# Value mixing in row tiles of 32 partitions, projection in row tiles of 64, and an interaction by three products of a, a + b and b - a

## The chip, the cores and the metric

The kernel runs on one core of a Trainium2 chip. The metric is the device time of one execution in microseconds. A core has TensorE (PE in the profile, PEld for its weight loads), VectorE (DVE), ScalarE (ACT), GpSimd (POOL) and SyncE (SP, which here only issues loads). Work is handed from engine to engine by semaphores that the kernel counts by hand.

## The reference, cut to what matters

For each of 512 batch rows there are N = 4 nodes with a real and an imaginary part of D = 512 numbers. They go through an attention among the 4 nodes with 8 heads of 64, an output projection, a complex product per node (the interaction), and a superposition:

```python
w = jax.nn.softmax(mag, axis=-1)                       # (b, head, 4, 4)
out_r = jnp.einsum('bhnm,bhmd->bhnd', w, vr)...        # value mixing
out_i = jnp.einsum('bhnm,bhmd->bhnd', w, vi)...
attn_r = out_r @ Wo_r.T + bo_r                         # projection
attn_i = out_i @ Wo_i.T + bo_i
R = einsum('bnd,ned->bne', attn_r, int_Wr) - einsum('bnd,ned->bne', attn_i, int_Wi)
I = einsum('bnd,ned->bne', attn_r, int_Wi) + einsum('bnd,ned->bne', attn_i, int_Wr)
phase = jnp.arctan2(Ii * Rj - Ri * Ij, Ri * Rj + Ii * Ij)
f = jnp.cos(phase) * strength[..., None]
sup_r = jnp.einsum('bijd,bjd->bd', f, R)
sup_i = jnp.einsum('bijd,bjd->bd', f, I)
```

After that come a norm, a complex measurement, a layer norm and a GELU. Everything in this part is float32.

## The kernel before

The batch is done in two halves of 256 rows (h = 0, 1). One hand-written list, `timeline()`, gives the steps, and every engine walks the same list and does its own part of each step; there is no scheduler. PSUM has 8 banks of 128 x 512, used in turn in the order of the tiles: `begin(key)` makes TensorE wait until the tile that had the bank 8 tiles ago has been read, and `full(eng, key)` lets another engine wait for a finished tile. Weights come through a ring of 3 slots that SyncE fills. A half runs encoder output (nodes), keys, queries and scores by head pair, the softmax, the values (`value`), and then:

- `mix` (L613 to L628 on TensorE). For a half there are G = 8 groups of 32 batch rows. A value tile `V[:, g, c, ...]` has (32 rows x 4 nodes) = 128 partitions. ScalarE evicts the real values and VectorE the imaginary ones (L1027). The softmax weights are spread over a block-diagonal 128 x 128 array `PR` by a product with the mask `msk`, by VectorE (L1066) for odd and by GpSimd (L1288) for even groups, in time with the steps. A step `("mix", h, gp)` takes 2 groups; each of its 4 tiles (one per head pair c) is 4 matmuls of 128 rows, 128 columns of weights and 128 columns of data. The result has real and imaginary parts of a head pair in alternating halves of the partitions, so each tile is evicted in 4 pieces of 64 x 256, by ScalarE (L809, even c) or VectorE (L1078, odd c).
- `attn_out` (L630 to L643). Two row blocks `np_`; for each of 4 output blocks `et` a real and an imaginary tile, each 4 matmuls with 128 rows and 512 columns. ScalarE evicts the real tile into `A[:, 0]` (L815), VectorE the imaginary one into `A[:, 1]` (L1086), and GpSimd makes `A[:, 2]` = a + b from both (L1309).
- `inter` (L645 to L665). Steps (et, np_), 8 in a half, each 3 tiles q of 8 matmuls with 256 columns: q = 0 is Wr a, q = 1 is Wi b, q = 2 is (Wr + Wi)(a + b). The weight sum `dw` is made by GpSimd (L1252) from the ring two steps ahead. ScalarE copies q = 0 to `sq` and q = 1 to R (L835); VectorE then does I = sq + R (L1098), R = sq - R (L1100) and I = q2 - I (L1102).
- `cosines` and `super` of block et - 1 stand between the `inter` steps of block et: a VectorE chain (L1113 to L1160 and L400 to L409) with three ScalarE operations in it. Those of the last block of a half stand behind the next half's nodes, or at the end.

The logical fp32 matmul shows as two MATMUL and two LDWEIGHTS records in the trace: L627 is written 128 times and has 256 of each.

`score` (L579) is the one place that packs the array today: it uses 4 column tiles of 32 columns, written as

```python
for j in range(NJ):
    at = (gs * NJ + g) * P + j * N * TB
    mm = pe.matmul(out_[j * N * TB:(j + 1) * N * TB, g, x, :], K[c % 2][:, x, at:at + N * TB],
                   Q[:, c % 2, x, :, at:at + N * TB], start=True, stop=True)
```

Of the kernel before, what the change touches and what calls it, by code (L numbers as in the profile page):

```python
# [41 lines left out]
P = 128  # L42
B, IN, HID, D, N, OUT, H = 512, 256, 256, 512, 4, 512, 8
HALVES = 2
# [20 lines left out]
def timeline():  # L65
    steps = [("enc",), ("encT",)]
    for h in range(HALVES):
# [20 lines left out]
        steps += [("mix", h, gp) for gp in range(G // 2)]  # L88
# [12 lines left out]
def tiles_of(step):  # L101
# [20 lines left out]
    if s == "mix":  # L122
        return [(("mix", *a, c), "mix_by_dve" if c % 2 else "mix_by_act", 4) for c in range(C)]
    if s == "attn_out":
        return [(("attn_out", *a, et, ri), "ai_ready" if ri else "ar_ready", 1) for et in range(KD) for ri in range(2)]
    if s == "inter":
        return [(("inter", *a, 0), "rr_ready", 1), (("inter", *a, 1), "rr_ready", 1), (("inter", *a, 2), "i_ready", 1)]
# [32 lines left out]
def build(nc, out, xT, w1, w2r, w2i, wqk, wvr, wvi, wor, woi, wint, mr, mi, wp, cols, rows, ident, mask, strength):  # L160
# [43 lines left out]
    for st in steps:  # L204
        if st[0] == "inter" or st == ("meas", 0):
            for op in range(2 if st[0] == "meas" else 1):
                unit_at[(st, op)] = len(units)
                tile = ("meas", 1, op, 2) if st[0] == "meas" else (*st, 2)
                units.append((st, op, number[tile]))

    with ExitStack() as ctx:
# [26 lines left out]
        msk = sb("msk", [P, 32 + TB])  # L238
# [10 lines left out]
        A = X[:].rearrange("p (r k n b) -> p r k n b", r=3, k=KD, n=N)  # L249
# [5 lines left out]
        MX = Y[:].rearrange("p (r c q) -> p r c q", r=2, c=C)  # L255

        def A_rows(r, k, rh):

            return A[:, r, k, :, rh * P:(rh + 1) * P].rearrange("p n (g b) -> p n g b", g=4)
# [5 lines left out]
        PR = t(32, 4096).rearrange("p (u q b) -> p u q b", u=4, q=32)  # L265
# [47 lines left out]
        for name, k in (("b2r", 16), ("b2i", 16), ("bqr", 4), ("bqi", 4), ("bkr", 4), ("bki", 4), ("bvr", 4),  # L313
                        ("bvi", 4), ("bor", 4), ("boi", 4), ("gr", 2), ("ber", 2), ("gi", 2), ("bei", 2)):
            bcol[name] = at
            at += k
# [116 lines left out]
        def _(sp):  # L433
# [7 lines left out]
                   "Wv": lambda r: (wvr, wvi)[r], "Wo": lambda r: (wor, woi)[r],  # L441
# [19 lines left out]
        def _(pe):  # L461
# [50 lines left out]
            for st in steps:  # L512
# [101 lines left out]
                if s == "mix":  # L614
                    h, gp = a

                    read_of(pe, ("value", h, 0, 2 * gp + 1))
                    read_of(pe, ("value", h, 1, 2 * gp + 1))
                    pe.wait_ge(sem("prob_by_pool"), h * G // 2 + gp + 1)
                    pe.wait_ge(sem("prob_by_dve"), h * G // 2 + gp + 1)  # L620
                    for c in range(C):
                        key = ("mix", h, gp, c)
                        begin(key)
                        for x in range(2):
                            for g in range(2):
                                gg = 2 * gp + g
                                mm = pe.matmul(bank(key)[:, (2 * x + g) * P:(2 * x + g + 1) * P],  # L627
                                               V[:, gg, c, x * P:(x + 1) * P],  # L628
                                               PR[:, gg % 4, (2 * c + x) * 4:(2 * c + x) * 4 + 4, :], start=True, stop=True)
                        mm.then_inc(sem("tile_full"), 1)  # L630
                if s == "attn_out":
                    h, np_ = a

                    read_of(pe, ("mix", h, 2 * np_ + 1, C - 2))
                    read_of(pe, ("mix", h, 2 * np_ + 1, C - 1))
                    for et in range(KD):
                        for r in range(2):
                            key = ("attn_out", h, np_, et, r)
                            begin(key)
                            w = weights(("attn_out", h, 0), ("Wo", r)).rearrange("p (k f) -> p k f", k=KD)  # L640
                            for k in range(C):
                                mm = pe.matmul(bank(key), w[:, k, et * P:(et + 1) * P], MX[:, r, k, np_ * 512:(np_ + 1) * 512],  # L642
                                               start=k == 0, stop=k == C - 1)  # L643
                            mm.then_inc(sem("tile_full"), 1)
                if s == "inter":  # L645
# [6 lines left out]
                    for q in range(3):  # L652
                        key = ("inter", h, et, np_, q)
                        begin(key)
                        if q == 2:

                            pe.wait_ge(sem("dw_ready"), unit_at[(st, 0)] + 1)
                            if et == 0:
                                pe.wait_ge(sem("asum_ready"), h * 8 + 8)
                        for n in range(2):  # L660
                            for k in range(KD):
                                lhs = w[:, n, q, k, :] if q < 2 else unit(st, 0).rearrange("p (n k e) -> p n k e", n=2, k=KD)[:, n, k, :]
                                rhs = A[:, q, k, 2 * np_ + n, :]
# [35 lines left out]
        def _(act):  # L699
# [3 lines left out]
            for st in steps:  # L703
# [68 lines left out]
                if s == "score":  # L772
                    h, c = a
                    if h and c == 0:

                        act.wait_ge(sem("r_ready"), 2 * KD * h)
# [8 lines left out]
                if s == "value" and a[1] == 0:  # L785
# [6 lines left out]
                    dst = V[:, g].rearrange("p c (u f) -> p c u f", u=4)[:, :, 0:4:3, :]  # L792
# [8 lines left out]
                if s == "mix":  # L801
                    h, gp = a
                    for c in range(0, C, 2):
                        key = ("mix", h, gp, c)
                        full(act, key)
                        for x, lo, r in ((0, 0, 0), (0, 64, 1), (1, 0, 1), (1, 64, 0)):
                            src = bank(key)[lo:lo + 64, x * 256:(x + 1) * 256]
# [604 lines left out]
```

## Time and profile before

| | us |
|---|---|
| median of 3 runs (lowest, highest) | 867.07 (866.41, 868.32) |
| the profiled execution | 864.99 |
| its span in the profile | 863.2 |
| PE busy in the span | 740.4 (86%) |
| DVE busy | 500.3 (58%) |
| ACT busy | 261.9 (30%) |
| POOL busy | 198.5 (23%) |

The profile describes one execution. PE, DVE, ACT and POOL busy times are sums of their instructions, without waits. 1.8 us of the execution lie outside the span. The "chain" follows the work that ended last back through whatever released it.

### The profile page before, as it was taken

How to read it: one execution, taken by the hardware profiler on the slowest of the kernel's cores; microseconds unless marked ns; L12 is line 12 of the kernel's file. 1: busy time of each engine (PE TensorE's matmuls, PEld its weight loads, DVE VectorE, ACT ScalarE, POOL GpSimd, SP SyncE). 2: the span in 40 equal slices, each digit the busy share in tenths (PEclk: the TensorE clock that was granted, in tenths of full speed). 3: DMA queues.
4: the chain of work that ended last, by engine and by line, in shares of the span. 5: the costliest groups of instructions: out<-in, count | busy, mean ns of one | idle time of the engine just before them, and what ended most of it. 6: DMA issues, size and time to landing. Idle time of an engine off the chain costs nothing.

```text
span 863.2 us, 9710 instructions
## 1 busy us (share of the span) xinstructions
PE 740.4 (86%) x4024; PEld 573.3 (66%) x4024; DVE 500.3 (58%) x663; ACT 261.9 (30%) x405; POOL 198.5 (23%) x120
## 2 busy tenths in 40 slices
PE   4999999998999999733998999989999999752582
PEld 3878888787446888622786887876448888542441
DVE  4334434228211299999699343246112599999977
ACT  1554455406101222131517545225101311021133
POOL 0031333311133221002002435102213233104042
PEclk9899999999999999965899999999999999876787
DMA  5241111100302223301301112003003223100001
GB/s 212 93 152 49 50 50 49 50 1 2 97 1 98 98 98 104 122 18 50 146 1 49 53 47 99 1 1 98 0 1 147 97 99 101 46 1 0 2 36 49
DMA packets 8875, 53.17 MB, mean 62 GB/s; under 512 B 1152, under 2 KB 1280, under 8 KB 3328
## 3 DMA queue, kind: packets, MB, share of 16 engines
q1 hardware_dynamic: 6912, 46.00, 15.0%
q0 software_dynamic: 1200, 4.98, 1.8%
q10 hardware_dynamic: 720, 1.57, 0.5%
q8 instruction: 32, 0.52, 0.2%
q14 instruction: 11, 0.09, 0.0%
HBM read 51.50 MB, written 1.05 MB: 61 GB/s over the span
## 4 chain that ended last, share of the span: by engine, by line
PE 54%; DVE 32%; ACT 6%; issue 4%; POOL 3%; DMA 1%; POOLq 0%; DVEq 0%; ACTq 0%
PE bank L474 25%; PE bank L642 13%; PE bank L664 7%; PE bank L546 5%; ACT Y L809 3%; DVE T L1127 2%; DVE T L405 2%; DVE T L400 2%; DVE T L1139 2%; DVE T L1132 2%; DVE T L1125 2%; DVE T L1138 2%; DVE T L1158 2%; DVE T L407 2%; DVE T L1133 1%
## 5 line engine op out<-in xcount | busy, mean ns | idle before, releaser
L664 PE MATMUL bank<-X,ring 128*128 128x256 f32 x512 | 113.3, 379 | 2.1 <-DVE X L1086 2.1
L642 PE MATMUL bank<-Y,ring 128*128 128x512 f32 x256 | 110.2, 592 | 0.0
L664 PEld LDWEIGHTS bank<-X,ring 128*128 128x128 f32 x512 | 97.1, 190 | 16.8 <-issue 3.7
L546 PE MATMUL bank<-hT,ring 128*128 128x256 f32 x256 | 65.1, 419 | 33.4 <-DVE T L1102 17.6
L642 PEld LDWEIGHTS bank<-Y,ring 128*128 128x128 f32 x256 | 48.5, 190 | 60.3 <-issue 59.8
L474 PE MATMUL bank<-Y_split,X_split 128*128 128x512 f32 x256 | 81.2, 396 | 3.7 <-DVE X_split L977 3.7
L546 PEld LDWEIGHTS bank<-hT,ring 128*128 128x128 f32 x256 | 53.6, 212 | 44.7 <-issue 22.8
L474 PE MATMUL bank<-X_split 128*128 128x512 f32 x192 | 75.3, 392 | 0.0
L1252 POOL TENSOR_TENSOR dw<-ring 128x1024 f32<-128x1024 f32 x18 | 49.0, 2723 | 97.8 <-DMA ring<-in_wint 78.0
L1009 DVE TENSOR_SCALAR T<-bank,col 64x512 f32<-64x512 f32 x64 | 48.0, 750 | 39.8 <-PE bank L474 38.1
L1266 POOL TENSOR_TENSOR X_split<-ring,X_split 128x1024 fp32r<-128x1024 f32 x12 | 29.8, 2503 | 157.4 <-ACT X_split L712 157.4
L1086 DVE TENSOR_SCALAR X<-bank,col 128x512 f32<-128x512 f32 x16 | 12.0, 750 | 91.1 <-PE bank L642 91.1
L474 PEld LDWEIGHTS bank<-Y_split,X_split 128*128 128x128 f32 x256 | 48.8, 190 | 14.8 <-DVE X_split L977 4.5
L664 PE MATMUL bank<-X,dw 128*128 128x256 f32 x256 | 57.9, 379 | 0.0
L664 PEld LDWEIGHTS bank<-X,dw 128*128 128x128 f32 x256 | 48.6, 190 | 6.6
L809 ACT ACTIVATE Y<-bank,col 64x256 f32<-64x256 f32 x64 | 30.0, 468 | 53.4 <-PE bank L627 51.9
L474 PE MATMUL bank<-Y_split,T_split 128*128 128x512 f32 x128 | 41.2, 399 | 3.4 <-ACT T L771 3.4
L977 DVE SCALAR_TENSOR_TENSOR X_split<-bank,col,Y_split 128x256 fp32r<-128x256 f32 x64 | 26.8, 476 | 25.6 <-ACT Y_split L737 25.6
L474 PEld LDWEIGHTS bank<-X_split 128*128 128x128 f32 x192 | 36.5, 190 | 7.6
L474 PE MATMUL bank<-Y_split,dw_split 128*128 128x512 f32 x128 | 40.2, 391 | 0.0
L474 PE MATMUL bank<-X_split,Y_split 128*128 128x512 f32 x128 | 40.1, 395 | 0.0
L1309 POOL TENSOR_TENSOR X<-X 128x512 f32<-128x512 f32 x16 | 20.2, 1261 | 86.3 <-DVE X L1086 86.3
(181 smaller groups left out, 1247.2 us busy)
## 6 DMA issues: line engine op xcount, KB each, us to landing
ring<-in_wint SPq DMA_DIRECT2D x16, 1024.0 KB, 4.7
ring<-in_wqk SPq DMA_DIRECT2D x8, 1024.0 KB, 4.8
ring<-in_w2r SPq DMA_DIRECT2D x4, 1024.0 KB, 6.0
ring<-in_w2i SPq DMA_DIRECT2D x4, 1024.0 KB, 5.2
T<-in_strength POOLq DMA_DIRECT2D x2, 2048.0 KB, 10.6
ring<-in_wvr SPq DMA_DIRECT2D x2, 1024.0 KB, 4.8
ring<-in_wvi SPq DMA_DIRECT2D x2, 1024.0 KB, 4.8
ring<-in_wor SPq DMA_DIRECT2D x2, 1024.0 KB, 4.9
```

The lines of the kernel that those rows point to most:

```text
L400: return eng.tensor_tensor(dst[:, k:N] if up else dst[:, 0:N - k], cc[:, o:o + N - k, :], s_ij, ALU.mult)
L405: eng.tensor_tensor(z, RI2[h][et][:, r], Wt[:], ALU.mult).then_inc(sem(name), 1)
L474: mm = pe.matmul(dst, lhs[x], rhs[y], start=start and n == 0, stop=stop and n == 2)
L546: mm = pe.matmul(bank(key)[:, d * HB:(d + 1) * HB], w[:, k, n % 2, d0:d0 + P], hT[:, e, k, h * HB:(h + 1) * HB], start=k == 0, stop=k == K ...
L642: mm = pe.matmul(bank(key), w[:, k, et * P:(et + 1) * P], MX[:, r, k, np_ * 512:(np_ + 1) * 512], start=k == 0, stop=k == C - 1)
L664: mm = pe.matmul(bank(key)[:, n * HB:(n + 1) * HB], lhs, rhs, start=k == 0, stop=k == KD - 1)
L809: act.activation(dst, src, ACT.Identity, bias=bias("bvi" if r else "bvr", c, lo, lo + 64)).then_inc(sem("mix_by_act"), 1)
L977: dve.scalar_tensor_tensor(S_node[1][:, e, 2 * dp + d, n], bank(key)[:, d * HB:(d + 1) * HB].rearrange("p (g b) -> p g b", g=G * NJ), bias ...
L1009: dve.tensor_scalar(dst, x, bb, None, ALU.add).then_inc(sem("qk_by_dve"), 1)
L1252: pool.tensor_tensor(d, part[0], part[1], ALU.add).then_inc(sem("dw_ready"), 1)
L1266: pool.tensor_tensor(split_ring[n % SPLITS][:, 1], split_source(n), split_ring[n % SPLITS][:, 0], ALU.subtract).then_inc(sem("w_lo_ready"), 1)
L1309: pool.tensor_tensor(A[:, 2, et, :, bb], A[:, 0, et, :, bb], A[:, 1, et, :, bb], ALU.add).then_inc(sem("asum_ready"), 1)
```

## The change

- The batch rows of a half are put in another order on the host (`xT`), so that each 32-partition strip j of a value tile holds 8 rows b of 4 nodes. The softmax weights need only an 8 x 8 mask per strip; one VectorE instruction of 128 x 2048 makes all of `PR` at `turn_back`, and the spreading in `mix` is gone from VectorE and GpSimd.
- `mix` goes by head pair c. For each of 2 heads x and 8 groups g it does 4 matmuls, one per strip j: 32 rows, 128 weight columns (real and imaginary part of one head side by side), 32 data columns, each strip into its own bank. That is 256 matmuls in a half where there were 64. A tile is evicted in 2 pieces of 128 x 256 (strips 0 and 2 by ScalarE, 1 and 3 by VectorE).
- In `attn_out` real parts lie on partitions 0 to 63 and imaginary ones on 64 to 127. Each matmul uses 64 rows, the real and the imaginary product alternate, and both tiles of a pair end together: 128 matmuls of 128 x 512 in a half where there were 64. It begins when all of `mix` has been evicted (it was: the first half of it). VectorE makes b + a and b - a from the PSUM tile and ScalarE's a, with two instructions; GpSimd's sum is gone.
- `inter` computes q = 0: (Wr + Wi) a, q = 1: Wi (a + b), q = 2: Wr (b - a), so that R = q0 - q1 and I = q0 + q2. ScalarE copies q0 only; VectorE does one instruction for R and one for I, each with a PSUM operand. The weight sum is wanted by the first tile of a step, not by the last.

```diff
@@ TensorE
 if s == "mix":
-    h, gp = a
...
-    for c in range(C):
-        key = ("mix", h, gp, c)
-        begin(key)
-        for x in range(2):
-            for g in range(2):
-                gg = 2 * gp + g
-                mm = pe.matmul(bank(key)[:, (2 * x + g) * P:(2 * x + g + 1) * P],
-                               V[:, gg, c, x * P:(x + 1) * P],
-                               PR[:, gg % 4, (2 * c + x) * 4:(2 * c + x) * 4 + 4, :], start=True, stop=True)
-        mm.then_inc(sem("tile_full"), 1)
+    h, c = a
...
+    for j in range(NJ):
+        begin(("mix", h, c, j))
+    for x in range(2):
+        for g in range(G):
+            for j in range(NJ):
+                rows_ = slice(j * P // NJ, (j + 1) * P // NJ)
+                out_ = bank(("mix", h, c, j))[:, x * HB:(x + 1) * HB].rearrange("p (n g b) -> p n g b", n=N, g=G)[:, :, g, :]
+                mm = pe.matmul(out_, V[rows_, g, c, x * P:(x + 1) * P], PR[rows_, c, g, x * N:(x + 1) * N, :],
+                               start=True, stop=True)
 if s == "attn_out":
-    read_of(pe, ("mix", h, 2 * np_ + 1, C - 2))
-    read_of(pe, ("mix", h, 2 * np_ + 1, C - 1))
+    read_of(pe, ("mix", h, C - 1, NJ - 2))
+    read_of(pe, ("mix", h, C - 1, NJ - 1))
...
+        for c in range(C):
...
+            for x in range(2):
+                for r in range(2):
+                    rows_ = slice(r * 64, (r + 1) * 64)
+                    mm = pe.matmul(bank(("attn_out", h, np_, et, r)), w[rows_, c % 2, x, et * P:(et + 1) * P],
+                                   MX[rows_, x, c, np_ * 512:(np_ + 1) * 512],
+                                   start=c == 0 and x == 0, stop=c == C - 1 and x == 1)
 if s == "inter":
-                        if q == 2:
+                        if q == 0:
                             pe.wait_ge(sem("dw_ready"), unit_at[(st, 0)] + 1)
-                            if et == 0:
-                                pe.wait_ge(sem("asum_ready"), h * 8 + 8)
...
-                                rhs = A[:, q, k, 2 * np_ + n, :]
+                                rhs = A[:, q, k, :].rearrange("p (j n f) -> p n j f", j=NJ, n=N)[:, 2 * np_ + n]
@@ VectorE
 if s == "turn_back":
+    dve.tensor_tensor(PR.rearrange("p c g y b -> p (c g y) b"), sm[6].unsqueeze(2).to_broadcast([P, 256, TB]),
+                      msk[:].unsqueeze(1).to_broadcast([P, 256, TB]), ALU.mult).then_inc(sem("prob_ready"), 1)
 if s == "attn_out":
-        dve.tensor_scalar(A_rows(1, et, np_), bank(key).rearrange("p (g n b) -> p n g b", g=4, n=N),
-                          bias("boi", et), None, ALU.add).then_inc(sem("ai_ready"), 1)
+        dve.wait_ge(sem("ar_ready"), (h * 2 + np_) * KD + et + 1)
+        dve.scalar_tensor_tensor(A_rows(1, et, np_), src, bias("boi", et), A_rows(0, et, np_), ALU.add, ALU.add).then_inc(sem("ai_ready"), 1)
+        dve.scalar_tensor_tensor(A_rows(2, et, np_), src, bias("boi", et), A_rows(0, et, np_), ALU.add, ALU.subtract).then_inc(sem("ai_ready"), 1)
 if s == "inter":
-                    dve.wait_ge(sem("rr_ready"), 2 * i + 2)
-                    dve.tensor_tensor(I, sq[:, i % 2, :].rearrange("p (n b) -> p n b", n=2), R, ALU.add).then_inc(sem("rr_ii_ready"), 1)
-                    dve.wait_ge(sem("rr_ii_ready"), i + 1)
-                    dve.tensor_tensor(R, sq[:, i % 2, :].rearrange("p (n b) -> p n b", n=2), R, ALU.subtract).then_inc(sem("r_ready"), 1)
+                    dve.wait_ge(sem("common_ready"), i + 1)
+                    full(dve, ("inter", h, et, np_, 1))
+                    dve.tensor_tensor(R, common, psR, ALU.subtract).then_inc(sem("r_ready"), 1)
                     full(dve, ("inter", h, et, np_, 2))
-                    dve.tensor_tensor(I, bank(("inter", h, et, np_, 2)).rearrange("p (n b) -> p n b", n=2), I, ALU.subtract).then_inc(sem("i_ready"), 1)
+                    dve.tensor_tensor(I, common, psI, ALU.add).then_inc(sem("i_ready"), 1)
```

On TensorE, where `mix` of the first half ends and `attn_out` begins, the kernel before has this (a bank number is the PSUM tile; x4 are four matmuls in a row into it):

```order
L627 MATMUL bank7<-T 128x128 x4
L627 MATMUL bank0<-T 128x128 x4
L627 MATMUL bank1<-T 128x128 x4
L642 MATMUL bank2<-Y,ring 128x512 x4
L642 MATMUL bank3<-Y,ring 128x512 x4
L642 MATMUL bank4<-Y,ring 128x512 x4
```

and the changed one has this, first a piece inside `mix`, then the beginning of `attn_out`:

```order
L627 MATMUL bank2<-T 128x4x8
L627 MATMUL bank3<-T 128x4x8
L627 MATMUL bank4<-T 128x4x8
L627 MATMUL bank5<-T 128x4x8
L627 MATMUL bank2<-T 128x4x8
...
L644 MATMUL bank2<-Y,ring 128x512
L644 MATMUL bank3<-Y,ring 128x512
L644 MATMUL bank2<-Y,ring 128x512
L644 MATMUL bank3<-Y,ring 128x512
```

What moved: neighbours in the queue now go to different banks and different row strips, four in `mix` and two in `attn_out`, and there are four times and twice as many of them.

On VectorE, in the second half's `inter` step (1, 1), between the last `cosines` and the first `super` instruction of block 0, before:

```order
L1139 TENSOR_TENSOR T<-T 128x1536
L1098 TENSOR_TENSOR Y<-sq,Y 128x512
L1100 TENSOR_TENSOR Y<-sq,Y 128x512
L1102 TENSOR_TENSOR Y<-bank,Y 128x512
L400 TENSOR_TENSOR T<-T 128x768
```

and now (L1085 and L1087 are the instructions of R and I, L1124 and L399 the old L1139 and L400):

```order
L1124 TENSOR_TENSOR T<-T 128x1536
L1085 TENSOR_TENSOR Y<-sq,bank 128x512
L1087 TENSOR_TENSOR Y<-sq,bank 128x512
L399 TENSOR_TENSOR T<-T 128x768
```

What moved: one of three VectorE instructions of every `inter` step is gone, the two left both read PSUM, and nothing else in the row changed its place.

## Rows read from the trace of the kernel before

**Rows 1.** The page's 40 slices: busy tenths, and the granted clock in tenths

```profile
PE   4999999998999999733998999989999999752582
DVE  4334434228211299999699343246112599999977
PEclk9899999999999999965899999999999999876787
```

**Rows 2.** The chain that ended last, both halves: start us, us, what

```profile
177.00 19.11 PE bank L474 x84
...
215.06 54.95 PE bank L642 x128
271.04 31.33 PE bank L664 x144
303.01 1.23 DVE T L1113
...
555.38 19.11 PE bank L474 x84
...
593.54 54.95 PE bank L642 x128
649.52 31.33 PE bank L664 x144
681.49 1.23 DVE T L1113
```

**Rows 3.** Timeline of the first half's `mix`: start us, us, engine, line, operation, operands, count, idle before

```profile
196.13 0.69 DVE L1027 COPY T<-bank 128x512 f32<-128x512 f32 x1 [2.03 <-PE bank L474]
196.74 2.35 DVE L1066 TENSOR_TENSOR T<-T,msk 128x1024 f32<-128x1024 f32 x2
...
198.21 7.38 PE L627 MATMUL bank<-T 128*128 128x128 f32 x64 [2.12 <-DVE T L1066]
199.38 11.84 ACT L809 ACTIVATE Y<-bank,col 64x256 f32<-64x256 f32 x24 [24.69 <-PE bank L627]
```

**Rows 4.** Groups of TensorE: rows*columns of weights, shapes, count | busy us, mean ns

```profile
L642 PE MATMUL bank<-Y,ring 128*128 128x512 f32 x256 | 110.2, 592 | 0.0
L627 PE MATMUL bank<-T 128*128 128x128 f32 x256 | 30.0, 277 | 8.0 <-DVE T L1066 4.3 <-ACT Y L809 3.7
L579 PE MATMUL bank<-T 128*32 128x64 f32 x1024 | 16.0, 220 | 0.0
...
L627 PEld LDWEIGHTS bank<-T 128*128 128x128 f32 x256 | 29.0, 192 | 9.5 <-issue 9.5
L579 PEld LDWEIGHTS bank<-T 128*32 128x32 f32 x1024 | 14.7, 110 | 2.5 <-issue 2.5
```

**Rows 5.** Groups of VectorE and ScalarE that read PSUM: count | busy us, mean ns

```profile
L1078 DVE TENSOR_SCALAR Y<-bank,col 64x256 f32<-64x256 f32 x64 | 30.9, 483 | 4.4 <-PE bank L627 2.5
L1210 DVE SCALAR_TENSOR_TENSOR T<-bank,rnorm,T 128x512 f32<-128x512 f32 x4 | 3.0, 747 | 0.1
...
L815 ACT ACTIVATE X<-bank,col 128x512 f32<-128x512 f32 x16 | 11.0, 687 | 90.9 <-PE bank L642 90.9
```

**Rows 6.** Timeline of VectorE, the second half's `inter` step (1, 1)

```profile
701.07 0.69 DVE L1098 TENSOR_TENSOR Y<-sq,Y 128x512 f32<-128x512 f32 x1
701.80 0.69 DVE L1100 TENSOR_TENSOR Y<-sq,Y 128x512 f32<-128x512 f32 x1
702.41 0.68 DVE L1102 TENSOR_TENSOR Y<-bank,Y 128x512 f32<-128x512 f32 x1
703.01 3.69 DVE L400 TENSOR_TENSOR T<-T 128x768 f32<-128x768 f32 x6
```

**Rows 7.** Two stretches: us, busy us (instructions) of PE, PEld, DVE, ACT, POOL, granted clock, DMA

```profile
681.00:740.00 59.00, 55.09 (x256) 48.15 (x254) 57.12 (x50) 10.48 (x14) 17.52 (x6) 1.00 0.31 107
740.00:818.00 78.00, 44.24 (x152) 35.09 (x152) 75.72 (x81) 12.87 (x13) 11.91 (x6) 0.72 0.00 0
```

**Rows 8.** Timeline of GpSimd, the second and third weight sum of the first half

```profile
274.96 4.84 POOL L1252 TENSOR_TENSOR dw<-ring 128x1024 f32<-128x1024 f32 x2 [2.77 <-DMA ring<-in_wint]
```

More of the change, by code:

```diff
@@ L87, in timeline @@
         steps += [("value", h, 1, g) for g in range(1, G)]
-        steps += [("mix", h, gp) for gp in range(G // 2)]
+        steps += [("mix", h, c) for c in range(C)]
         steps += [("attn_out", h, 0), ("attn_out", h, 1)]
@@ L122, in tiles_of @@
     if s == "mix":
-        return [(("mix", *a, c), "mix_by_dve" if c % 2 else "mix_by_act", 4) for c in range(C)]
+        return [(("mix", *a, j), "mix_by_dve" if j % 2 else "mix_by_act", 2) for j in range(NJ)]
     if s == "attn_out":
-        return [(("attn_out", *a, et, ri), "ai_ready" if ri else "ar_ready", 1) for et in range(KD) for ri in range(2)]
+        return [(("attn_out", *a, et, ri), "ai_ready" if ri else "ar_ready", 1 + ri) for et in range(KD) for ri in range(2)]
     if s == "inter":
-        return [(("inter", *a, 0), "rr_ready", 1), (("inter", *a, 1), "rr_ready", 1), (("inter", *a, 2), "i_ready", 1)]
+        return [(("inter", *a, 0), "common_ready", 1), (("inter", *a, 1), "r_ready", 1), (("inter", *a, 2), "i_ready", 1)]
     if s == "norm":
@@ L157, in loads_of, with build @@
     return []
-def build(nc, out, xT, w1, w2r, w2i, wqk, wvr, wvi, wor, woi, wint, mr, mi, wp, cols, rows, ident, mask, strength):
+def build(nc, out, xT, w1, w2r, w2i, wqk, wvr, wvi, wo, wint, mr, mi, wp, cols, rows, ident, mask, strength):
     steps = timeline()
@@ new lines, in _ @@
+                    if c == 0:
+                        read_of(pe, ("value", h, 0, G - 1))
+                        read_of(pe, ("value", h, 1, G - 1))
+                        pe.wait_ge(sem("prob_ready"), h + 1)
+                    for j in range(NJ):
[7 more added lines that the diff above has]
+                                               start=True, stop=True)
+                                if x == 1 and g == G - 1:
+                                    mm.then_inc(sem("tile_full"), 1)
@@ L631, in _ @@
                 if s == "attn_out":
                     h, np_ = a
-                    read_of(pe, ("mix", h, 2 * np_ + 1, C - 2))
-                    read_of(pe, ("mix", h, 2 * np_ + 1, C - 1))
+                    read_of(pe, ("mix", h, C - 1, NJ - 2))
+                    read_of(pe, ("mix", h, C - 1, NJ - 1))
                     for et in range(KD):
                         for r in range(2):
[L638 to L644, printed above, removed]
+                            begin(("attn_out", h, np_, et, r))
+                        for c in range(C):
+                            w = weights(("attn_out", h, 0), ("Wo", c // 2)).rearrange("p (c x f) -> p c x f", c=2, x=2)
+                            for x in range(2):
[4 more added lines that the diff above has]
+                                                   start=c == 0 and x == 0, stop=c == C - 1 and x == 1)
+                                    if c == C - 1 and x == 1:
+                                        mm.then_inc(sem("tile_full"), 1)
@@ L1302, in _ @@
                     h, np_ = a
-                    for et in range(KD):
-                        i = (h * 2 + np_) * KD + et + 1
-                        pool.wait_ge(sem("ar_ready"), i)
-                        pool.wait_ge(sem("ai_ready"), i)
-                        bb = slice(np_ * P, (np_ + 1) * P)
-                        pool.tensor_tensor(A[:, 2, et, :, bb], A[:, 0, et, :, bb], A[:, 1, et, :, bb], ALU.add).then_inc(sem("asum_ready"), 1)
                     if np_ == 0:
@@ L1398 @@
         "ident": np.eye(P, dtype=np.float32),
[L1399 to L1400 removed]
+        "mask": np.tile(np.eye(TB, dtype=np.float32), (P // TB, 1)),
         "strength": np.asarray(r_strength).reshape(B, 16).T[None],
```

121 lines of the change are left out of this document (43 added, 78 removed).

## The prediction

> **What bounds the kernel now.** I read the 40 slices first, then the chain, then the timeline around `mix` and inside `inter`. The slices [rows 1] show TensorE full up to slice 16 (about 360 us) while VectorE is at 2 to 4 tenths, and then a stretch with VectorE at 9 and TensorE sinking; the second half repeats it. The chain [rows 2] says the same in order: values to 196.11 (177.00 + 19.11), `attn_out` from 215.06 to 270.01, `inter` from 271.04, and with the third `inter` step VectorE takes over at 303.01. In the second half the marks are 574.49, 593.54, 648.49, 649.52 and 681.49. So three stretches matter: (1) from the last value matmul to the first of `attn_out`, 18.95 us and 19.05 us; (2) the seam between `attn_out` and `inter`, 1.03 us each time; (3) the VectorE chain after 303 and after 681, where every VectorE instruction counts at full price: 57.12 of 59 us and 75.72 of 78 us busy [rows 7].
>
> **Stretch 1, `mix`, now.** TensorE needs 7.38 us for 64 records, 0.115 us each, so a half's 128 records are some 14.7 us of work; the rest is waiting [rows 3]. It starts 2.1 us late because VectorE evicts the last value tile (0.69) and then spreads two groups (2.35) [rows 3]. Then ScalarE evicts without a gap, 24 pieces in 11.84 us, and banks come free at its pace [rows 3].
>
> **Stretch 1, changed.** What goes: the spreading. The one mask instruction has 2048 elements, twice the 1024 of L1066, so 2 x 1.18 = 2.4 us, once, behind the first imaginary value tile. VectorE waits 2.03 us between value tiles there [rows 3], so the 0.4 us left over delay one eviction while the other banks cover it: nothing on the path. Uncovered it would cost 2.4 us a half. TensorE then starts 0.69 + 0.1 = 0.8 us after the last value matmul.
>
> TensorE's own time is the open question, since the trace has no row tile. There are 512 records in a half. A record now streams only 32 columns, but still loads 128 columns of weights. What a load costs: 192 ns for 128 columns and 110 ns for 32 [rows 4], so 82 ns for 96 columns, about 0.11 us for 128, as long as the whole 0.115 us record of today. So the loads set the pace and the narrower data gains nothing. Bounds: if the loads of four strips go on at once, a record costs 0.115/4 = 0.029 us and a half 14.7 us; if one at a time, 0.115 and 58.9 us. The nearest rows are those of `score`: four column tiles, where 1024 records of 64 columns were busy 16.0 us, 0.0156 each, against 0.0575 for 64 columns at the pace of `mix` (0.115 for 128): 3.7 at once. Their loads too: 14.7 us for 1024, 0.0144 each, where a 32-column load by the slope above is 0.027: at least 1.9 at once [rows 4]. I take four at once, because the products at 3.7 are measured and the row strips read other partitions, as the column tiles do not; a gain below 14.7 us is excluded by the load.
>
> The end: a pair's last tiles finish together, and `attn_out` now waits for all of them. VectorE has 4 pieces of 0.483 us and a little issue time, 2.0 us; ScalarE 4 of 0.493 (11.84/24) [rows 3, 5]. With 0.2 us of latency that is 2.2 us. Evictions of earlier pairs hide behind the next pair's 3.7 us. Sum: 0.8 + 14.7 + 2.2 = 17.7 us against 18.95 and 19.05, a **gain of 1.3 us a half**, 2.6 together.
>
> The Trainium skill ("TensorE: Matmul & The Clock Gate", Part 3: Packing small matmuls — row/col tiling) gives a measured speed-up of 3.07 for four row tiles with 512 columns, not 4. By it a record would be 0.0375 us, a half 19.2 us, and the whole sum below would turn from a gain of 6.9 us to a loss of about 2. The trace shows 3.7 for column tiles and nothing for rows; it is rival 3.
>
> **`attn_out`.** A half had 128 records in 54.95 us, 0.43 each. It will have 256 of the same 512 columns with 64 rows. If the real and the imaginary product always overlap, 54.95 us stay; if never, 109.9. Loads (0.11) hide under 0.43. Again `score` is the nearest row and I take full overlap: 0. Evictions: ScalarE 0.69 and two VectorE instructions of 0.747 per pair [rows 5], 2.2 us in a pair's 6.9 us, hidden.
>
> **Stretch 2, the seam.** `inter` waits for the last b + a and b - a: latency 0.2, ScalarE 0.687, hand-over 0.1, twice 0.747, hand-over 0.1, together 2.6 us instead of 1.03 [rows 2, 5]: a **loss of 1.5 us a half**, 3.0 together. GpSimd's additions fall away; nobody on the path waited for them. The weight sum is now wanted at the start of a step instead of two thirds in. The ring slots for the second and third step come free at the end of `attn_out`, 270.01, and both sums are ready at 279.80 [rows 8], while the second step starts at 271.04 + 10.44 = 281.5 (a third of 31.33, [rows 2]). Later sums have two steps, 20.9 us, for one load and one sum. So this wait stays hidden by 1.7 us at its tightest; if the cover were gone, each us missing would cost a us.
>
> **Stretch 3, `inter` on VectorE.** Today a step holds VectorE from 701.07 to 703.01, 1.94 us; the instruction that reads PSUM takes 0.60 from start to next start, the pair ahead of it 0.73 and 0.61 [rows 6]. Two PSUM readers will take 1.21. That is 0.73 us less a step. The first three steps of a half are hidden behind TensorE, which sets the start of the chain as before (31.33 us after `inter` begins plus one instruction). The five from (1, 1) to (3, 1) lie inside the chain, in either half: 5 x 0.73 = 3.65 us, a **gain of 7.3 us** in all. ScalarE's missing copy is worth nothing. What is late next is still VectorE: TensorE's eight steps of 10.44 us end 83.5 us after `inter` begins, at 733 in the second half, while VectorE is busy without a break to 818 [rows 7]. R and I now both empty banks on VectorE, and TensorE may run less far ahead: hidden for the same reason.
>
> **Sum:** -2.6 + 3.0 - 7.3 = -6.9 us. Against the profiled execution, 864.99, that is 858.1; the median of before lies 2.1 us above that execution, so I forecast **860.2** us, 0.8% faster. If the small terms err by a microsecond or two each it lies between 853 and 864.5. About 0.2%, 1.7 us, is what a measurement of this kernel can tell from no change.
>
> **Rivals.**
> 1. *Only two loads at once* (what the load rows prove, [rows 4]). A record is 0.0575, a half's `mix` 29.4 us instead of 14.7: +29.4 in all, less 6.9, so 889.6. This is the mechanism for the other side: it decides from a record of 0.0354 us on, where 1024 records eat the 6.9 us. For it: no row shows more than 1.9 loads at once. Against: that figure is a busy sum limited by the 64 data columns beside it. 0.08.
> 2. *One load at a time.* 58.9 us a half, +88.4: about 949. Against it stand the load rows. 0.08.
> 3. *Packing at three instead of four.* A record is 0.038, a half 19.6, +9.8 in all: 870. Latency between the two records of one fp32 product, or between strips, would do it. 0.09.
> 4. *The pairs in `attn_out` don't overlap.* +109.9: 970. `score` speaks against it. 0.05.
> 5. *The clock falls in `mix`.* It was granted in full through `mix` and fell to its lower level in slices 17 and 18, where TensorE was busy only 3 tenths [rows 1]. Each strip now streams little between loads. At 1.2 GHz `mix` takes 14.7 us more a half and a first piece of `attn_out` some 3 more: +35, 895. 0.06.
> 6. *The change on VectorE brings nothing*: PSUM readers or GpSimd beside them are slower by what is saved. Then 867.5. 0.06.
>
> **How the numbers follow.** The forecast has 0.58. Forecast, rivals 6, 3 and 1 hold 0.81, so the range is 853 to 892. Faster: 0.58 and a little of rival 6, 0.59. Within 0.2%: 0.10, from 6 and the near part of 3. Slower: the rest, 0.31.
>
> **What the changed profile would show.** Right: `mix` has 1024 records busy about 29 us, TensorE starts it 0.8 us after the values and `attn_out` some 17.7 us after them; `attn_out` lasts 55 us a half with 512 records; the seam is 2.6 us; VectorE's `inter` step takes 1.2 us; the chain leaves TensorE at the third `inter` step again. Wrong: weight loads of `mix` in file (records 0.06 or 0.11 apart), `attn_out` near 110 us, the granted clock at half in `mix`, TensorE waiting for the weight sum, or a VectorE step still near 1.9 us.

## The result and the profile after

| | before | changed |
|---|---|---|
| median (lowest, highest) us | 866.74 (866.28, 868.32) | 881.84 (877.44, 882.0) |
| the profiled execution, its span | 864.99, 863.2 | 881.68, 879.8 |

The kernel before has one more run here than in the table ahead of the prediction. The medians lie 15.1 us apart, where the changed kernel was forecast to be 6.9 us faster. The ratio is 1.0159, 95% interval 1.0124 to 1.0193, so it is slower, by less than 2%. The time lies in the range given; the sign is wrong.

The page's slices of the changed kernel, next to [rows 1]:

```profile
PE   4999999999998999943998999999998999774582
...
PEclk9999999996799999976899999985999999887787
```

TensorE is as full as before, but the granted clock has two new notches: 6 and 7 in slices 9 and 10, 8 and 5 in slices 26 and 27 (counted from 0, as the prediction counts them). In [rows 1] it stands at 9 in all four. The chain puts them in the code (compare [rows 2]: start us, us, what):

```profile
178.55 19.07 PE bank L473 x84
198.46 23.79 PE bank L627 x509
222.27 1.58 ACT Y L809 x4
224.10 58.07 PE bank L644 x256
284.56 32.96 PE bank L666 x144
...
564.62 19.07 PE bank L473 x84
584.52 24.12 PE bank L627 x509
...
610.49 57.73 PE bank L644 x256
670.61 31.33 PE bank L666 x144
```

`mix` is 24 us, `attn_out` 58. The stretches show why (us, busy us and instructions of PE, PEld, DVE, ACT, POOL, then granted clock, DMA share and GB/s):

```profile
198.40:202.20 3.80, 3.75 (x136) 3.78 (x136) 0.00 (x0) 0.00 (x0) 0.00 (x0) 1.00 0.02 4
202.20:208.60 6.40, 6.40 (x135) 6.40 (x132) 1.66 (x4) 1.57 (x4) 0.00 (x0) 0.53 0.01 3
208.60:222.30 13.70, 13.70 (x259) 13.59 (x256) 3.32 (x8) 3.16 (x9) 0.00 (x0) 0.50 0.01 2
224.10:230.10 6.00, 6.00 (x16) 2.77 (x18) 0.00 (x0) 0.00 (x0) 2.34 (x1) 0.52 0.87 266
230.10:282.20 52.10, 52.03 (x244) 24.37 (x240) 9.86 (x14) 4.86 (x8) 0.00 (x0) 1.00 0.03 10
284.60:287.90 3.30, 3.30 (x8) 2.64 (x9) 0.00 (x0) 0.00 (x0) 0.79 (x1) 0.51 1.00 422
588.20:608.60 20.40, 20.40 (x388) 20.38 (x384) 4.98 (x12) 4.70 (x12) 0.00 (x0) 0.50 0.01 2
```

The reader is to see three things. The first head pair, at full clock, took 3.8 us for its 128 records (the window's edge takes in a few of the next). From 202.2 us the clock is at its lower level, 1.2 GHz, and a pair takes 6.4 us and more. And TensorE did not pause while it was so: 20.40 of 20.40 us busy. The clock came back at 230, 6 us into `attn_out`. The second half repeats this.

TensorE's groups, next to [rows 4] (weights' rows*columns, shapes, count, busy us, mean ns):

```profile
L644 PE MATMUL bank<-Y,ring 64*128 64x512 f32 x512 | 115.7, 612 | 3.5 <-ACT Y L809 3.5
...
L627 PE MATMUL bank<-T 32*128 32x32 f32 x1024 | 48.1, 362 | 1.7 <-issue 1.7
...
L627 PEld LDWEIGHTS bank<-T 32*128 32x128 f32 x1024 | 47.9, 290 | 2.5 <-issue 2.5
```

Products and loads of `mix` are busy for the same 48 us where 29 were expected. VectorE's `inter` step, next to [rows 6]:

```profile
722.18 0.69 DVE L1085 TENSOR_TENSOR Y<-sq,bank 128x512 f32<-128x512 f32 x1
722.78 0.68 DVE L1087 TENSOR_TENSOR Y<-sq,bank 128x512 f32<-128x512 f32 x1
723.38 3.70 DVE L399 TENSOR_TENSOR T<-T 128x768 f32<-128x768 f32 x6
```

It takes 1.20 us from 722.18 to 723.38.

**Where the 16.6 us between the spans come from**, from the chains of both: the values end 1.51 us later (197.62 against 196.11; the clock also fell for 3.4 us at 55.8 in this execution). From there to `attn_out`, 26.48 and 26.80 us instead of 18.95 and 19.05: +7.53 and +7.75. `attn_out` +3.12 and +2.78. The seams, 2.39 us each, +1.36 and +1.36. `inter` at the lower clock after the first seam, +1.63. VectorE's chain, -5.65 and -4.55. That is +16.8; the other -0.2 is spread over the stretches between these.

Theory at this point: rival 5, the clock falls because each product of `mix` streams 32 columns between loads of 128. Its rivals: row tiles themselves bring the clock down, by whatever their activity is; or row tiles run slower than thought and the clock is a by-product.

### The profile page after: what moved, and what is told of

It is laid out like the page before. It is cut to its first block, busy times and chain, and to the rows that moved or that the text cites. A ratio compares the mean times of both kernels' runs of the same rounds, so it can differ in the third digit from the quotient of the medians.

```text
span 879.8 us, 11635 instructions
## 1 busy us (share of the span) xinstructions
PE 765.7 (87%) x5048; PEld 600.9 (68%) x5048; DVE 472.8 (54%) x625; ACT 235.6 (27%) x357; POOL 160.1 (18%) x96
## 3 DMA queue, kind: packets, MB, share of 16 engines
q10 hardware_dynamic: 720, 1.57, 0.5%
## 4 chain that ended last, share of the span: by engine, by line
PE 58%; DVE 30%; ACT 4%; issue 4%; POOL 3%; DMA 1%; POOLq 0%; DVEq 0%; ACTq 0%
PE bank L473 25%; PE bank L644 13%; PE bank L666 7%; PE bank L627 5%; PE bank L545 5%; DVE T L1112 2%; DVE T L404 2%; DVE T L399 2%; DVE T L1124 2%; DVE T L1110 2%; DVE T L1123 2%; DVE T L1117 2%; DVE T L1143 2%; DVE T L406 1%; DVE T L1118 1%
## 5 line engine op out<-in xcount | busy, mean ns | idle before, releaser
L644 PE MATMUL bank<-Y,ring 64*128 64x512 f32 x512 | 115.7, 612 | 3.5 <-ACT Y L809 3.5
L644 PEld LDWEIGHTS bank<-Y,ring 64*128 64x128 f32 x512 | 54.4, 195 | 63.5 <-issue 59.7
L545 PE MATMUL bank<-hT,ring 128*128 128x256 f32 x256 | 62.2, 407 | 29.3 <-DVE T L1085 17.5
L1237 POOL TENSOR_TENSOR dw<-ring 128x1024 f32<-128x1024 f32 x18 | 46.6, 2592 | 219.9 <-DMA ring<-in_wint 200.9
L1070 DVE SCALAR_TENSOR_TENSOR X<-bank,col,X 128x512 f32<-128x512 f32 x16 | 12.0, 750 | 97.8 <-ACT X L816 97.8
L627 PEld LDWEIGHTS bank<-T 32*128 32x128 f32 x1024 | 47.9, 290 | 2.5 <-issue 2.5
L627 PE MATMUL bank<-T 32*128 32x32 f32 x1024 | 48.1, 362 | 1.7 <-issue 1.7
```

Of the source, the lines that this page charges most:

```text
L545: mm = pe.matmul(bank(key)[:, d * HB:(d + 1) * HB], w[:, k, n % 2, d0:d0 + P], hT[:, e, k, h * HB:(h + 1) * HB], start=k == 0, stop=k == K ...
L627: mm = pe.matmul(out_, V[rows_, g, c, x * P:(x + 1) * P], PR[rows_, c, g, x * N:(x + 1) * N, :], start=True, stop=True)
L644: mm = pe.matmul(bank(("attn_out", h, np_, et, r)), w[rows_, c % 2, x, et * P:(et + 1) * P], MX[rows_, x, c, np_ * 512:(np_ + 1) * 512], s ...
L1237: pool.tensor_tensor(d, part[0], part[1], ALU.add).then_inc(sem("dw_ready"), 1)
```

## Experiments

The kernel before ran beside each of them on the same chip: 865.91 us for experiments 1 to 4, 865.80 for 5 to 7, 866.27 for 8. "Wide" names the second kernel below.

**1. The new interaction alone**, `mix` and `attn_out` left in products of 128 rows.

```diff
 # kernel before, with only these of the change
 if s == "inter":
-    lhs = w[:, n, q, k, :] if q < 2 else unit(st, 0)...
+    lhs = w[:, n, 2 - q, k, :] if q else unit(st, 0)...
...
 if s == "attn_out":
-    dve.tensor_scalar(A_rows(1, et, np_), bank(key)..., bias("boi", et), None, ALU.add)...
+    dve.scalar_tensor_tensor(A_rows(1, et, np_), src, bias("boi", et), A_rows(0, et, np_), ALU.add, ALU.add)...
+    dve.scalar_tensor_tensor(A_rows(2, et, np_), src, bias("boi", et), A_rows(0, et, np_), ALU.add, ALU.subtract)...
```

> The kernel before with only the new interaction (products with a, a + b, b - a) and the evictions that it needs; mix and attn_out stay in full 128-row products. If the loss of the changed kernel comes from the row-tiled mix alone, this part keeps its gain: VectorE saves 5 x 0.73 us a half plus what less contention gives (the changed kernel's chain was 5.6 and 4.5 us shorter), the seam costs 1.4 us a half: 867 - 10 + 3 = about 860, with mix at 19 us, attn_out at 55 us and the granted clock at 1.0 in both. Rival: the new interaction is itself no gain (its VectorE instructions only look short because TensorE runs late), then 866 to 869.

Measured: 854.96 us (853.2 to 856.41), ratio 0.9871 [0.9851, 0.989]. Its chain:

```profile
215.04 54.94 PE bank L642 x128
271.63 31.33 PE bank L662 x144
```

The time is 5 us below the 860 expected. The seam is 1.65 us, 0.6 more than before and not 1.4: in full products the real tile ends half a pair ahead of the imaginary one, and ScalarE's part is done by then. VectorE's chain is 7.7 and 4.6 us shorter than before, where 5.6 and 4.5 were expected (where the 7.7 come from stands below, under VectorE). So the interaction gains 11 us by itself, and all of the loss, and more, lies in `mix` and `attn_out`.

**2. Row tiles with wide data.** Each product of `mix` streams up to four groups' columns. Surplus columns land in places that later products overwrite, so the result is the same.

```diff
 for g in range(G):
     for j in range(NJ):
-        out_ = bank(("mix", h, c, j))[...][:, :, g, :]
-        mm = pe.matmul(out_, V[rows_, g, c, ...], PR[rows_, c, g, x * N:(x + 1) * N, :],
+        e = min(g + 4, G)
+        out_ = bank(("mix", h, c, j))[...][:, g:e]
+        mm = pe.matmul(out_, V[rows_, g, c, ...], PR[rows_, c, g:e, x * N:(x + 1) * N, :],
```

> The changed kernel, but every mix product streams the softmax columns of up to four groups (128, at the end 96, 64, 32 columns) instead of one (32), with the same weights; the columns too many fall on places of the bank that their own product writes later, so the result stays the same. Clock theory: a record costs its 128-column load (0.029 us in four strips at the full clock, 0.053 at the lower one), the wider data are free, TensorE keeps the full clock, mix takes about 15 us a half instead of 23.9, attn_out 55 instead of 58: 881.8 - 2 x 9 - 2 x 3 - 1.6 = about 856 to 859. Rival (the strips themselves are slow once all engines work: banks, evictions, the array's own overlap): 3.3 times the columns make it no faster, 882 or more.

Measured: 855.53 us (853.78 to 859.81), ratio 0.9885 [0.9853, 0.9917]. Chain, and the stretches of `mix` and `attn_out`:

```profile
196.24 14.50 PE bank L628 x512
212.53 55.22 PE bank L645 x256
270.14 31.33 PE bank L667 x144
```

```profile
196.20:210.80 14.60, 14.49 (x512) 14.41 (x512) 5.01 (x13) 4.79 (x13) 0.00 (x0) 1.00 0.02 4
212.50:267.70 55.20, 55.17 (x256) 28.40 (x256) 9.88 (x14) 4.81 (x7) 2.36 (x1) 1.00 0.13 39
```

More work took less time: 14.50 us instead of 23.8 to 24.1, at a granted clock of 1.00. The row tiles are innocent. At full clock 512 records in 14.50 us are 0.0283 us each, four times as fast as the 0.115 of [rows 3], and the pairs of `attn_out` overlap fully. The Trainium skill ("TensorE: Matmul & The Clock Gate", Part 3) has 3.07 for four row tiles of 512 columns; for these, whose pace is their loads, the trace shows 4.1, and it decides.

**3. Half as wide.** The same edit with `e = min(g + 2, G)`, 64 columns.

> The same with up to two groups (64 columns). Clock theory: somewhere between; either the clock still falls (about 880) or it stays (about 857), and the time goes with the granted clock in mix, not with the number of columns. Rival (strips are slow by themselves): slightly above 882.

Measured: 859.43 us (858.16 to 861.89), ratio 0.9928 [0.9904, 0.9952]. `mix` was 14.50 us in both halves here too, at a granted clock of 1.00. The medians of this and the wide kernel lie 3.9 us apart, their profiled executions 5.2. In the latter the difference is three short falls of the clock elsewhere, 1.6 to 1.7 us each: one between 55 and 60 us, one in the second half's `inter`, and this one at the start of its `attn_out`:

```profile
585.00:588.30 3.30, 1.51 (x20) 0.98 (x16) 1.66 (x4) 1.57 (x4) 2.57 (x2) 1.00 0.16 38
588.30:591.70 3.40, 3.40 (x10) 1.61 (x8) 0.00 (x0) 0.00 (x0) 0.97 (x1) 0.50 1.02 324
```

**4. Narrow data without row tiles.** The kernel before, each product of `mix` streaming 32 of its 128 columns; three quarters of the value mixing are left out.

```diff
-mm = pe.matmul(bank(key)[:, (2 * x + g) * P:(2 * x + g + 1) * P],
+mm = pe.matmul(bank(key)[:, (2 * x + g) * P:(2 * x + g) * P + 32],
                V[:, gg, c, x * P:(x + 1) * P],
-               PR[:, gg % 4, (2 * c + x) * 4:(2 * c + x) * 4 + 4, :], start=True, stop=True)
+               PR[:, gg % 4, (2 * c + x) * 4, :], start=True, stop=True)
```

> The kernel before with each mix product streaming 32 columns instead of 128 (three quarters of the value mixing are left out), still 128 rows and no row tiles; number of products, loads, evictions and waits as before. If few data columns between loads are what brings the clock down, it falls in mix here too: 64 records take about 13 us instead of 7.4, the first part of attn_out is slow, 875 to 885. If the row tiles bring it down, the clock stays at 1.0 and the time is 865 to 868. In both cases a record at the full clock stays near 0.115 us if the load sets the pace, and falls to about 0.05 us or less if it doesn't.

Measured: 887.47 us, one execution, with three quarters less to compute in `mix`. The chain and the stretches:

```profile
197.80 27.09 PE bank L627 x128
224.89 57.11 PE bank L642 x128
```

```profile
197.80:224.90 27.10, 27.10 (x129) 27.10 (x130) 16.85 (x31) 14.72 (x32) 3.82 (x2) 0.51 0.00 1
224.90:229.00 4.10, 4.10 (x5) 1.62 (x6) 1.93 (x4) 0.27 (x1) 1.36 (x1) 0.51 0.36 116
588.30:613.50 25.20, 25.20 (x129) 25.20 (x130) 16.86 (x31) 14.67 (x32) 3.82 (x2) 0.55 0.00 1
588.30:590.80 2.50, 2.50 (x23) 2.50 (x23) 1.36 (x3) 1.36 (x3) 0.00 (x0) 0.99 0.00 0
```

The time lies 2.5 us above the 875 to 885 expected. The fall of the clock is here without any row tile, and it reaches 4 us into `attn_out`. Experiments 2 and 4 together show the cause: narrow data behind wide loads, not the tiling. The pause of 2.1 us ahead of `mix` is no rival: the kernel before has it too ([rows 3]) and kept the full clock ([rows 1]), and where a fall did follow it, in experiment 7, the clock was back after 3.4 us. The last line has what the second half did before the clock fell: 23 records in 2.50 us, 0.109 each, where products of 128 columns took 0.115. So at full clock the load does set the pace, and narrow data gains nothing. Why the clock falls under it stays open; the runs show only that it does.

**5. The strips in file.** The changed kernel with j as the outer loop and g as the inner one, so that eight products in a row use the same 32 partitions.

```diff
-for g in range(G):
-    for j in range(NJ):
+for j in range(NJ):
+    for g in range(G):
```

> The changed kernel with the order of value mixing turned round: the strip j is the outer loop and the group g the inner one, so eight matmuls in a row use the same 32 partitions, and only the neighbours at a change of strip use different ones. Nothing else differs. If the four-fold overlap of the loads comes from neighbours in the queue lying in different row strips, a record now costs a whole load, about 0.11 us: 512 records are 56 us at least in a half where the first pair of the changed kernel went at 0.029, and with the clock at its lower level more; the chain would show 56 to 80 us for a half's mixing and the time would be 950 us or more. If 32-row loads are short by themselves (a quarter of a 128-row load) whatever their order, mixing takes the 24 us of the changed kernel and the time is 878 to 884.

Measured: 989.38 us, one execution. `mix` took 82.6 and 80.4 us:

```profile
195.90:278.50 82.60, 82.59 (x512) 82.50 (x512) 6.13 (x14) 6.72 (x16) 0.00 (x0) 0.51 0.00 1
637.10:641.00 3.90, 3.84 (x42) 3.87 (x42) 0.00 (x0) 0.00 (x0) 0.00 (x0) 0.99 0.00 0
```

A record is 0.161 us at the lower clock where the changed kernel's were 0.050 to 0.053 (128 in 6.4 us, 388 in 20.4). The second line is the start of the second half's `mix`, at full clock: 42 records in 3.90 us, 0.093 each against 0.029 in the changed kernel. The four-fold overlap needs neighbours in the queue that use different strips. The price of the other order lies between rival 1 of the prediction (0.0575) and rival 2 (0.115), so loads on one strip are not wholly in file either; which part of them overlaps, no run shows. My upper end of 80 us for a half was passed by 2.6 and 0.4.

**6. Two waits made later**, on the wide kernel. `attn_out` waited for the last pair of `mix` ahead of its first product though only c = 3 reads it, and `inter` for b + a and b - a though q = 0 reads a alone.

```diff
 if s == "attn_out":
-    read_of(pe, ("mix", h, C - 1, NJ - 2)); read_of(pe, ("mix", h, C - 1, NJ - 1))
+    read_of(pe, ("mix", h, C - 2, NJ - 2)); read_of(pe, ("mix", h, C - 2, NJ - 1))
 ...
+    if c == C - 1 and np_ == 0 and et == 0:   # ahead of the products of c = 3
+        read_of(pe, ("mix", h, C - 1, NJ - 2)); read_of(pe, ("mix", h, C - 1, NJ - 1))
 if s == "inter":      # et == 0
-    read_of(pe, ("attn_out", h, 1, KD - 1, 1))
+    elif q == 1: read_of(pe, ("attn_out", h, 1, KD - 1, 1))
```

> The kernel with wide data in the value mixing (each matmul streams up to four groups' columns, 128 of them), and two waits of TensorE made later: attn_out waits for the evictions of the last pair of mixing only ahead of the first product that reads them (c = 3), and inter waits for b + a and b - a only ahead of q = 1, since q = 0 reads a alone. If the tail behind mixing (16.28 us from the first mixing product plus wait, 14.50 of them products) and the seam of 2.39 us are plain waits, the 1.8 us tail goes but for what remains of it behind 12 of a pair's 16 records (5 us: nothing), and the seam shrinks to latency plus ScalarE's eviction, some 1.1 us: 1.7 + 1.3 us a half, 6 us in all, 849.5 us where the wide one had 855.5. If instead the clock falls at another place because the engine is given no pause, or banks come free too late (the second pair of attn_out needs the banks of mixing's last tiles), no gain: 854 to 857.

Measured: **846.89 us** (846.57 to 847.25), ratio 0.9785 [0.977, 0.98]. The fastest kernel of this study, 2.15% faster than before. Chain, and the seam in the timeline of the first half:

```profile
196.70 14.49 PE bank L628 x512
211.19 55.13 PE bank L648 x256
```

```profile
266.36 0.69 ACT L821 ACTIVATE X<-bank,col 128x512 f32<-128x512 f32 x1 [6.18 <-PE bank L648]
...
267.14 2.18 PE L671 MATMUL bank<-X,dw 128*128 128x256 f32 x9 [0.82 <-issue]
```

The tail behind `mix` is gone (196.70 + 14.49 = 211.19, where `attn_out` starts) and the seam is 0.82 us instead of 2.39: with the tail of 1.79 us that is 6.7 us for both halves, where 6 were expected. The medians are 8.6 apart. The rest fits with the clock: the wide kernel's executions spread over 6 us, and these over 0.7 (experiment 8 comes back to it).

**7. The later wait on the interaction alone**, the edit of `inter` above on experiment 1.

> The kernel before with the new interaction alone (value mixing and projection in full 128-row products), and inter waiting for b + a and b - a only ahead of q = 1. The real tile of the last pair of attn_out ends 1.7 us before the imaginary one, so a is ready by the time attn_out ends and the seam of 1.65 us falls to 0.1 us or so: 1.5 us a half, 3.0 in all, 852.0 us where the interaction alone had 855.0. If VectorE's b + a and b - a aren't ready by q = 1 (2 to 3.5 us later), or the seam is set by something else, no gain. Beside the wide kernel with late waits this tells what is left of the row tiles' own worth: if value mixing in row tiles gains the 1.9 us a half that the chains show and both seams are gone, the row-tiled one is 2 to 4 us faster than this; if not, they are the same.

Measured: 852.32 us (848.36 to 855.01), ratio 0.9842 [0.9804, 0.988]. The seam is gone, 215.81 + 54.94 = 270.75:

```profile
215.81 54.94 PE bank L642 x128
270.75 31.09 PE bank L663 x144
```

Behind the pause of 2.1 us ahead of the first half's `mix` the clock fell once:

```profile
197.80:201.20 3.40, 3.40 (x19) 3.40 (x17) 0.75 (x2) 1.81 (x4) 0.00 (x0) 0.50 0.00 0
```

The row-tiled kernel of experiment 6 is 5.4 us faster than this, 2 to 4 were expected. Its start of `attn_out` stands 15.3 us behind the values; here it was 20.4 (with a fall of the clock in it) and 19.0. Against that stand its two seams of 0.82 us, where this kernel has none. So once the clock is kept, row tiles are worth their trouble, though the interval of this run is wide.

**8. A third VectorE instruction**, on the wide kernel, and the wide kernel again beside it.

```diff
+dve.tensor_tensor(I, common, psR, ALU.subtract).then_inc(sem("third"), 1)   # overwritten below
 dve.tensor_tensor(R, common, psR, ALU.subtract).then_inc(sem("r_ready"), 1)
+dve.wait_ge(sem("third"), i + 1)
```

> The kernel with wide data in the value mixing, with a third VectorE instruction of 512 elements and a PSUM operand in every inter step (it writes a value into I's place that the right one replaces). If its price, 0.60 us from start to next start, counts in the five steps inside VectorE's chain of either half and nowhere else, this is 10 x 0.60 = 6.0 us slower than the same kernel without it, run beside it. If what the lost instruction really bought was more, since a faster VectorE also keeps clear of GpSimd's two weight operations at the end of the first half's chain (they overlapped two VectorE instructions in the kernel before, at some 2 us), the difference is 8 us. If the instruction is hidden, 0.

> The kernel with wide data in the value mixing once more, unchanged, as the partner of the run with a third VectorE instruction: 0.985 to 0.991 of the kernel before, 853 to 858 us.

Measured: 864.86 us (860.06 to 869.44) against 861.10 (854.3 to 862.59) for the wide kernel beside it; ratios to before 0.9982 [0.9959, 1.0006] and 0.9928 [0.9901, 0.9955]. The wide kernel misses its own expectation of 853 to 858: in experiment 2 it had 855.53 on the same chip. The difference of the two is 3.8 us, neither 6 nor 8, with spreads of 8 to 9 us; the traces are sharper, but the wide kernel's is of its fastest execution, 854.3. In the second half the chain, from its first instruction to the last step's next one (L1154 there), went from 132.12 to 135.66 us, +3.5 where 3.0 was expected. In the first half it grew by only 1.1. The end of the chain there, of the wide kernel and then of the one with the third instruction:

```profile
396.61 2.45 DVE L408 TENSOR_TENSOR T<-T 128x256 f32<-128x256 f32 x1
...
396.34 4.94 POOL L1252 TENSOR_TENSOR X_split<-ring,X_split 128x1024 fp32r<-128x1024 f32 x2 [66.32 <-ACT X_split L715]
```

```profile
402.00 0.42 DVE L408 TENSOR_TENSOR T<-T 128x256 f32<-128x256 f32 x1
...
402.07 4.89 POOL L1254 TENSOR_TENSOR X_split<-ring,X_split 128x1024 fp32r<-128x1024 f32 x2 [70.33 <-ACT X_split L715]
```

The same VectorE instruction takes 2.45 us when it begins behind GpSimd's start and 0.42 when it begins ahead of it. In the kernel before, two instructions were caught so, one of 2.71 and one of 2.44 us. How many are caught is a matter of timing: my second theory, that a slower VectorE runs into more of it, had the sign of this case wrong. So the first half adds 3.0 us of instructions and loses 2.0 at this end; both chains together grew by 4.6 us. The profiled executions lie 9.7 us apart; the other 5.1 are the clock, as follows.

The two traces also bear on the spread. TensorE stands still for 1.8 to 2.4 us at four places of either (behind `mix` and at the seam, in both halves). In the one with the third instruction the clock fell when it went on at three of them, and in its partner at none; the stretches right behind the three, and the first of them in the partner:

```profile
214.00:217.20 3.20, 3.20 (x10) 1.61 (x8) 0.00 (x0) 0.00 (x0) 1.43 (x1) 0.50 0.99 332
589.40:592.80 3.40, 3.40 (x11) 1.60 (x9) 0.00 (x0) 0.00 (x0) 1.03 (x1) 0.50 1.00 276
647.60:650.80 3.20, 3.20 (x8) 2.58 (x9) 0.00 (x0) 0.00 (x0) 0.71 (x1) 0.50 1.00 425
```

```profile
212.60:216.00 3.40, 3.40 (x16) 1.84 (x18) 0.00 (x0) 0.00 (x0) 2.33 (x1) 1.00 0.81 243
```

Each fall costs about 1.7 us: `attn_out` was 56.92 us with one and 55.23 without. The weight transfers that run there (DMA share up to 1.00) run in the partner too, without a fall. The kernel of experiment 6 has no pause behind `mix` and 0.82 us at the seam; its trace shows a granted clock of 1.00 from 26 to 360 us and from 456 to 722, and its times agree to 0.7 us. That pauses of this length now and then cost a fall is the reading that fits; no run tested it by itself.

## Why the prediction was wrong, point by point

**The step that failed** is in stretch 1, `mix` changed: "So the loads set the pace and the narrower data gains nothing." At full clock that is so (0.109 us a record with 32 columns in experiment 4). But the 14.7 us behind it rest on rows at full clock, and the sum carried that clock over to a stretch where the narrower data is what loses: it has no term for the clock, which fell to its lower level in `mix` and cost some 24 us. The right mechanism stood beside it as rival 5, at a chance of 0.06. The one fall that the prediction reads in [rows 1], slices 17 and 18, stands where TensorE was busy only 3 tenths; that was one kind of fall, and no row showed that it was the only one. Rival 5's price was too high: 14.7 us a half were said, but 14.50 became 23.8 and 24.1, +9.3 and +9.6. The first pair still ran at full clock, and each later one took 6.4 to 7.0 us, where twice 3.6 is 7.2. With 2.9 and 2.5 us in `attn_out` it is some 24 us, not 35.

**The range.** That 881.84 lies in it is luck: it reached up to 892 for rivals 3 and 1, three or two loads at once, and with the clock kept the trace shows four. Rival 5, which happened, stood outside it at 895.

**`mix` otherwise.** Right: start 0.84 us behind the values (0.8 said), 0.0283 us a record at full clock (0.029 said), four at once, one mask instruction off the path. The tail was 1.8 us against 2.2: pieces of 128 x 256 took 0.39 to 0.42 us each, four in 1.57 and 1.66. With the clock kept, values to `attn_out` is 17.1 us (experiment 2), where I said 17.7.

**`attn_out`.** Full overlap, right: 55.22 us at full clock against 54.95.

**The seam.** 2.39 us against 2.6, a loss of 1.4 us a half. The size was right, but only 0.6 us of the loss is the interaction's price (experiment 1); the rest comes from the pair that ends together. And much of the seam was a wait that was put too early: experiment 6 takes 1.6 us of it away. I costed the wait and didn't ask whether the first tile needed it.

**VectorE.** The step of 1.20 us against 1.21 was right, and the five steps too: laid side by side, the chains of before and after differ by 3.63 us at the end of the fifth step in either half, 3.65 were said. The term was undersized all the same, since the chain became 5.65 and 4.55 us shorter. In the first half, the other 2.0 us are the second instruction of before (L407, 2.71 us where it takes 0.69 elsewhere) that is no longer caught beside GpSimd's weight operation; with the interaction alone neither was caught, and the chain was 7.7 us shorter. In the second half the other 0.9 us are three small things in the trace of before: one instruction at 1.10 us where it takes 0.69 elsewhere, behind the start of a GpSimd instruction (753.51), and one wait of 0.46 us, which both are gone after, and 0.2 us around GpSimd's last weight operations.

```profile
753.91 1.10 DVE L1100 TENSOR_TENSOR Y<-sq,Y 128x512 f32<-128x512 f32 x1
801.23 1.76 DVE L1138 TENSOR_TENSOR T<-T 128x1536 f32<-128x1536 f32 x1 [0.46 <-DVE T L1134]
```

**The sum** with the clock kept: the forecast was 860.2, and the wide kernel gave 855.53 and 861.10 in two sets of runs on one chip. What was missing from the sum is the term of the clock; the other misses, VectorE's extra 3 us above all, are small beside it.

The Trainium skill ("TensorE: Matmul & The Clock Gate", Part 1) has the clock follow how busy the engine has been, with idle gaps as what to avoid. Here the rows show TensorE busy for 20.40 of 20.40 us and the lower level, and the measured clock decides; by a rule of pauses alone `mix` would have kept its 14.5 us.

## What to carry to other kernels

When an edit makes each matmul's data narrower and leaves its weights as wide, don't carry the clock of the old rows over: price the stretch at both levels, and what follows it too. If the loads set the pace, stream more columns than needed into places that are overwritten later; it cost nothing here with 64 or 128 columns and gave back the clock, 14.5 us instead of 24. And for every wait that a change gathers at the head of a stage, ask which product is the first to need it: two moved waits were worth 6.7 us by the chains.

## What the runs showed of the hardware that I had not expected

- TensorE's granted clock fell to the lower level under a queue without a gap, in both halves of the three kernels that streamed 32 columns behind each load of 128 in `mix` (two with row tiles, one without), for 25 us and more. With 64 or 128 columns `mix` was at full clock in every profiled execution, but for a single fall of 3.4 us in the kernel of experiment 7, right behind a pause of 2.1 us.
- Four 32-row tiles of float32 load and multiply at four times the pace of one full product, 0.0283 against 0.115 us a record, if neighbours in the queue lie in different strips; with eight products in a row on one strip a record took 0.093 us at full clock, and 0.161 against 0.050 at the lower one.
- One VectorE instruction of 128 x 256 took 0.42 us where a GpSimd weight operation began behind it, and 2.45 us where one had begun ahead of it.
